# Rows normalised in place by ScalarE during the convolution, and statistics spread over two routing batches

### Which function is being tuned?

```python
x = x + _L0_attn_ref(_layernorm(x), ...)
x = x + _L0_xattn_ref(ctx_2048, ctx_2048, _layernorm(x), ...)     # the convolution, in two groups of 8 sequences
x = x + _L0_ffn_ref(_layernorm(x), ...)                           # routing, then the experts

def _layernorm(x, axis=-1, eps=1e-05):
    m = jnp.mean(x, axis=axis, keepdims=True)
    v = jnp.var(x, axis=axis, keepdims=True)
    return (x - m) / jnp.sqrt(v + eps)

# _L0_ffn_ref
logits = hs @ router_gate.T
probs = jax.nn.softmax(logits.astype(jnp.float32), axis=-1)
topk_scores, topk_idx = jax.lax.top_k(probs, TOP_K)
topk_scores = topk_scores / jnp.sum(topk_scores, axis=-1, keepdims=True)
order = jnp.argsort(topk_idx.T.reshape(-1))
# each expert multiplies the normalised rows of the tokens that chose it,
# and the weighted result is added to the token's row
```

### What does the change do?

In the second group of the convolution, GpSimd computes the reciprocal roots of the first 16 tiles at the group's start, and with them -mean x root; ScalarE normalises the 16 tiles in place, one in each of the heads 10 to 25, after their sums have been stored; SP stores them to `xn_rows` in four pieces of 1 MB. Routing's first 16 tiles are therefore transposed straight from `x_res`, and VectorE's normalisation, with its buffers and stores, is left for the last 16. The statistics of these 16, which VectorE computed ahead of routing's first batch, stand between the small steps of the first two batches, and GpSimd's reciprocal root for them stands ahead of the second batch's scatters. Five of the eight loads of expert weights no longer wait for a normalised tile.

```diff
--- before.py
+++ after.py
@@ -1026,12 +1026,18 @@
             x2_rstd_step = sem("x2_rstd_step")
             x2_rstd = sem("x2_rstd")
             x2_stored = sem("x2_stored")
+            x2_normal = sem("x2_normal")
+            x2_rows_stored = sem("x2_rows_stored")
             w_down_load = sem("w_down_load")
 
 
             Y_START, PRODS_START, XT_START, X2_START = TAP_BUFS, 2, 2, 8
             Z_START, XT_DONE_START, HALVED_START = 2, 2, 2
             QUADS = SH // PAIR_BUFS
+            X2_FIRST_HEAD = 10
+            X2_STORE_TILES = 4
+            X2_ROW_STORES = GT // X2_STORE_TILES
+            xn_tiles = xn_rows.rearrange("(t p) e -> p t e", p=P)
 
 
             Z_ORDER = list(range(0, GT, 2)) + list(range(1, GT, 2))
@@ -1088,6 +1094,12 @@
                             sp.wait_ge(y_ready, k * TAP_BUFS + (g * SH + r + 1 - TAP_BUFS + Y_START))
                             sp.dma_start(taps[r][:], skewed[ds(k * TAP_BUFS + r, 1), :, :].rearrange("o p c -> p (o c)"))\
                                 .then_inc(tap_load[r], 16)
+                        if g and k >= QUADS - X2_ROW_STORES:
+
+                            first = (k - (QUADS - X2_ROW_STORES)) * X2_STORE_TILES
+                            sp.wait_ge(x2_normal, first + X2_STORE_TILES)
+                            sp.dma_start(xn_tiles[:, first:first + X2_STORE_TILES, :],
+                                         x_res[:, first:first + X2_STORE_TILES, :]).then_inc(x2_rows_stored, 16)
 
             @block.gpsimd
             def _(pool):
@@ -1129,12 +1141,18 @@
 
                         reciprocal_sqrt(pool, all_rstd[:, GT:NT], all_moments[:, GT:NT, 1], var_eps[:, GT:NT],
                                         newton[:, GT:NT], c_rstd_step, 0, c_rstd, passed)
+                    else:
+
+                        pool.wait_ge(x2_moments, GT)
+                        reciprocal_sqrt(pool, all_rstd[:, 0:GT], all_moments[:, 0:GT, 1], var_eps[:, 0:GT],
+                                        newton[:, 0:GT], x2_rstd_step, 0, x2_rstd, passed)
+                        wait_apart(pool, x2_rstd, 1, passed)
+                        pool.tensor_tensor(newton[:, 0:GT], all_moments[:, 0:GT, 0], all_rstd[:, 0:GT], ALU.mult)\
+                            .then_inc(x2_rstd, 1)
+                        wait_apart(pool, x2_rstd, 2, passed)
+                        pool.tensor_scalar(newton[:, 0:GT], newton[:, 0:GT], -1.0, None, ALU.mult).then_inc(x2_rstd, 1)
                     quads(pool, lambda k, r: head_step(g, k, r))
                     fold(g, QUADS - 1, PAIR_BUFS - 1)
-
-                pool.wait_ge(x2_moments, GT)
-                reciprocal_sqrt(pool, all_rstd[:, 0:GT], all_moments[:, 0:GT, 1], var_eps[:, 0:GT],
-                                newton[:, 0:GT], x2_rstd_step, 0, x2_rstd, passed)
 
             @block.tensor
             def _(pe):
@@ -1219,11 +1237,22 @@
                     act.wait_ge(prods_ready, k * PAIR_BUFS + (r + g * SH + 1 - 2 + PRODS_START))
                     ring_of(q_ring[r % 2], q_g, k * PAIR_BUFS + r).then_inc(q_ring_ready, 1)
 
+                def normalise_x2(t):
+
+                    if t == 0:
+                        act.wait_ge(x2_rstd, 3)
+                        act.wait_ge(x2_stored, 16)
+                    act.activation(x_res[:, t, :], x_res[:, t, :], ACT.Identity, bias=newton[:, t:t + 1],
+                                   scale=all_rstd[:, t:t + 1]).then_inc(x2_normal, 1)
+
                 def head_step(g, k, r):
                     if not (is_int(k, QUADS - 1) and r + 1 >= PAIR_BUFS):
                         turn_q(g, *head_at(k, r, 1))
                     if not (is_int(k, QUADS - 1) and r + PAIRS_AHEAD >= PAIR_BUFS):
                         turn_ctx(g, *head_at(k, r, PAIRS_AHEAD))
+                    t = k * PAIR_BUFS + r - X2_FIRST_HEAD
+                    if g and 0 <= t < GT:
+                        normalise_x2(t)
 
                 for g in range(2):
                     act.wait_ge(ctx_load, 16 * g + 16)
@@ -1341,6 +1370,7 @@
         ROW_BUFS = 6
         AHEAD = 5
         ROUTE_OPS = 24
+        N_ROUND = GT // (2 * BATCH)
 
 
         LAST_ROUND = RING - 1
@@ -1554,7 +1584,8 @@
                 sp.dma_start(w_router[:], router_t.rearrange("(c p) n -> p c n", p=P)).then_inc(router_load, 16)
                 for e in range(NE):
 
-                    sp.wait_ge(n_ready, e * BATCH + 1)
+                    if e > NE // 2:
+                        sp.wait_ge(n_ready, (e - NE // 2) * BATCH + 1)
                     for half in range(2):
                         if e:
 
@@ -1572,7 +1603,7 @@
                     sp.wait_ge(pairs_scattered[par], ROUNDS * BATCH * TOP * 16)
 
                 for par in range(2):
-                    sp.wait_ge(n_stored[par], ROUNDS * BATCH * 16)
+                    sp.wait_ge(n_stored[par], (ROUNDS - N_ROUND) * BATCH * 16)
 
                 def load_pairs(kk, r, last):
                     n = tile_no(kk, r)
@@ -1611,11 +1642,11 @@
 
                 pool.affine_select(out=before_b[:], in_=ones_b[:], compare_op=ALU.is_gt, fill=0.0, base=0,
                                    pattern=[[1, P]], channel_multiplier=-1).then_inc(m_consts, 1)
-                pool.wait_ge(m_moments, GT)
-                reciprocal_sqrt(pool, all_rstd[:, GT:NT], all_moments[:, GT:NT, 1], var_eps[:, GT:NT], newton[:, GT:NT],
-                                m_rstd_step, 0, m_rstd, passed)
-
                 def scatter_pairs(k, par, last):
+                    if first_round(k) and par == 1:
+                        pool.wait_ge(m_moments, GT)
+                        reciprocal_sqrt(pool, all_rstd[:, GT:NT], all_moments[:, GT:NT, 1], var_eps[:, GT:NT],
+                                        newton[:, GT:NT], m_rstd_step, 0, m_rstd, passed)
                     wait_apart(pool, pair_rows_ready, batch_no(k, par) + 1, passed)
                     for i in range(BATCH):
                         for s in range(TOP):
@@ -1663,7 +1694,8 @@
 
                 pool.wait_ge(tiles_known, 1)
                 for par in range(2):
-                    pool.wait_ge(n_stored[par], ROUNDS * BATCH * 16)
+                    pool.wait_ge(n_stored[par], (ROUNDS - N_ROUND) * BATCH * 16)
+                pool.wait_ge(x2_rows_stored, X2_ROW_STORES * 16)
                 for r in range(AHEAD):
                     gather(0, r)
                 pool.wait_ge(x2_stored, X2_STORES * 16)
@@ -1675,12 +1707,13 @@
 
                 def n_transposes(k, par, i):
                     t = batch_no(k, par) * BATCH + i
-                    pe.wait_ge(n_ready, t + 1)
+                    if t >= GT:
+                        pe.wait_ge(n_ready, t - GT + 1)
 
                     pe.wait_ge(nt_kept, t + 1 - 2 + NT_START)
+                    rows = xn_c[par * BATCH + i][:] if t >= GT else x_res[:, t, :]
                     for c in range(EC):
-                        last = pe.transpose(ps_x[:, i % 2, c * P:c * P + P], xn_c[par * BATCH + i][:, c * P:c * P + P],
-                                            ident[:])
+                        last = pe.transpose(ps_x[:, i % 2, c * P:c * P + P], rows[:, c * P:c * P + P], ident[:])
                     last.then_inc(nt_done, 1)
 
                 def logits(k, par, i):
@@ -1799,6 +1832,8 @@
 
 
                     act.wait_ge(x2_stored, stored_by(e))
+                    if e < NE // 2:
+                        act.wait_ge(x2_rows_stored, X2_ROW_STORES * 16)
                     for half in range(2):
                         act.wait_ge(w_half_load[half], e * 16 + 16)
                         act.activation(w_gu_hi[:, ds(e, 1), 2 * half:2 * half + 2, :].rearrange("p o c f -> p (o c) f"),
@@ -1813,8 +1848,9 @@
                     for i in range(BATCH):
                         t = batch_no(k, par) * BATCH + i
                         buf = par * BATCH + i
-                        act.wait_ge(n_ready, t + 1)
-                        act.dma_start(xn_view[:, ds(t, 1), :], xn_c[buf][:].unsqueeze(1)).then_inc(n_stored[par], 16)
+                        if t >= GT:
+                            act.wait_ge(n_ready, t - GT + 1)
+                            act.dma_start(xn_view[:, ds(t, 1), :], xn_c[buf][:].unsqueeze(1)).then_inc(n_stored[par], 16)
                         act.wait_ge(nt_done, t + 1)
                         act.activation(xt_c[i % 2][:], ps_x[:, i % 2, :], ACT.Copy).then_inc(nt_kept, 1)
                         if i == 1 and not (first_round(k) and par == 0):
@@ -1891,14 +1927,21 @@
                 def n_row(k, par, i):
                     t = batch_no(k, par) * BATCH + i
                     buf = par * BATCH + i
-                    if not first_round(k):
+                    if k > N_ROUND:
 
                         dve.wait_ge(nt_done, t + 1 - 2 * BATCH)
                         if i == 0:
 
-                            dve.wait_ge(n_stored[par], k * (BATCH * 16))
+                            dve.wait_ge(n_stored[par], (k - N_ROUND) * (BATCH * 16))
```

(23 more changed lines are left out.)

### What does the profiler show before the change?

The page is one execution under the profiler, slowest core; times in us unless marked ns, Lnnn a source line. Parts: engine busy times, 40 slices in busy tenths (PEclk is TensorE's granted clock), DMA queues, the critical chain, the costliest instruction groups (busy, mean ns, idle before and its releaser), DMA issues. The chain is left out here.

```text
span 1555.5 us, 30810 instructions
## 1 busy us (share of the span) xinstructions
PE 1437.6 (92%) x8785; PEld 1204.2 (77%) x8785; DVE 1124.3 (72%) x3220; ACT 852.9 (55%) x2149; POOL 643.3 (41%) x831
## 2 busy tenths in 40 slices
PE   5899999999999999968999799996882999999997
PEld 5788888888888888756777677776881888888885
DVE  5788888888888887755888888888664555555553
ACT  3877777777877777743222322220331555555554
POOL 2011111111111111125888468873665455555553
PEclk9999999999999999979999999997555999999999
DMA  7544344343444443636221341113783465566663
GB/s 201 126 108 107 97 107 102 100 104 98 105 104 109 110 110 93 203 147 221 56 55 49 136 149 55 55 42 122 179 217 96 78 114 104 103 107 108 110 110 52
DMA packets 89429, 172.89 MB, mean 111 GB/s; under 512 B 26032, under 2 KB 26032, under 8 KB 88240
## 3 DMA queue, kind: packets, MB, share of 16 engines
q1 hardware_dynamic: 59696, 115.12, 27.5%
q0 software_dynamic: 17952, 35.54, 12.9%
q10 hardware_dynamic: 11616, 20.27, 4.5%
HBM read 77.84 MB, written 44.53 MB: 79 GB/s over the span
## 5 line engine op out<-in xcount | busy, mean ns | idle before, releaser
L1165 PE MATMUL ps_y<-pairs,taps 128*128 128x288 f32 x1280 | 313.2, 408 | 7.8 <-DVE prods L1299 5.6
L1165 PEld LDWEIGHTS ps_y<-pairs,taps 128*128 128x128 f32 x1280 | 243.6, 191 | 77.0 <-issue 7.3
L871 ACT ACTIVATE probs<-neg_scores,neg_max 128x256 f32<-128x256 f32 x512 | 255.4, 505 | 22.3 <-DVE neg_max L675 22.1
L675 DVE CUSTOM_DVE_ANT_0 neg_scores<-ps_scores,alibi 128x256 f32<-128x256 f32 x512 | 194.7, 417 | 77.8 <-PE ps_scores L538 60.2
L2072 DVE TENSOR_TENSOR down_lo<-w_down,down_hi 128x1024 fp32r<-128x1024 f32 x71 | 87.1, 1226 | 130.9 <-ACT down_hi L1856 130.9
L1658 POOL DMA_INDIRECT out<-y_row,back x71 | 111.8, 1575 | 150.2 <-DMA out<-y_row,back 103.5
L881 ACT ACTIVATE probs_t<-ps_probs_t 128x512 f32<-128x512 f32 x208 | 124.1, 597 | 86.7 <-PE ps_probs_t L549 86.6
L549 PE MATMUL ps_probs_t<-ident,probs 128*128 128x128 f32 x1024 | 155.0, 274 | 5.6 <-ACT probs L871 5.5
L1204 ACT ACTIVATE q_ring<-q_g 128x512 f32<-128x512 f32 x64 | 40.2, 630 | 218.4 <-DVE ps_y L1292 206.4
L419 POOL COPY inv_wide<-inv_sum 128x512 f32<-128x512 f32 x32 | 18.8, 615 | 310.0 <-DVE inv_sum L691 310.0
L549 PEld LDWEIGHTS ps_probs_t<-ident,probs 128*128 128x128 f32 x1024 | 122.0, 141 | 17.3 <-ACT probs L871 7.4
(11 more groups left out here) (206 smaller groups left out, 3698.7 us busy)
## 6 DMA issues: line engine op xcount, KB each, us to landing
q_stack<-q_hi SPq DMA_DIRECT2D x128, 128.0 KB, 2.3
k_stack<-k_hi SPq DMA_DIRECT2D x128, 128.0 KB, 2.3
taps<-kernel_pad SPq DMA_DIRECT2D x64, 256.0 KB, 3.0
x_in<-in_x SPq DMA_DIRECT2D x16, 512.0 KB, 3.6
q_stack<-q_lo SPq DMA_DIRECT2D x64, 128.0 KB, 2.3
k_stack<-k_lo SPq DMA_DIRECT2D x64, 128.0 KB, 2.3
x_rows<-x_mid SPq DMA_DIRECT2D x16, 512.0 KB, 3.1
ctx_g<-in_ctx_t SPq DMA_DIRECT2D x2, 4096.0 KB, 13.2
```

Of the source, the lines that this page charges most:

```text
L675: last = dve.tensor_tensor_reduce(neg_scores[h % 2][:, tt, :], ps_scores[h % 2][:, tt, :], alibi[h % 2][:, P - P * tt:P - P * tt + T], -Q_ ...
L871: last = act.activation(probs[h % 2][:, tt, :], neg_scores[h % 2][:, tt, :], ACT.Exp, bias=neg_max[par][:, h, tt:tt + 1], scale=-1.0, accu ...
L1165: last = pe.matmul(ps_y[par][:, lc, :].rearrange("p (b q) -> p b q", b=GB)[:, :, 0:PAIRS], taps[r][:, block_cols:block_cols + P], pairs[r] ...
```

### How long did it take before?

| what | value |
|---|---|
| median of 3 runs | 1554.98 us (1554.39 to 1557.47) |
| profiled execution | 1557.24 us, span 1555.5 us |
| TensorE busy | 1437.6 us, 92% |
| VectorE busy | 1124.3 us, 72% |
| ScalarE busy | 852.9 us, 55% |
| GpSimd busy | 643.3 us, 41% |
| second group of the convolution | about 882 to 1067 us |
| routing | about 1068 to 1190 us |
| busy share of the 16 DMA engines, 950 to 1000 us / 1110 to 1150 us | 0.18 / 1.05 to 1.11 |

### What happened to the run time?

Slower: a run takes 0.51% more time than it did.

The changed kernel takes 1564.69 us (median of 8 runs, 1559.64 to 1566.41); the kernel before took 1555.99 us beside it (8 runs). The ratio estimated from these runs is 1.0051, with a 95% interval of 1.0036 to 1.0065: slower by half a per cent. The two medians are 8.70 us apart. The profiled execution took 1564.71 us, with a span of 1563.0 us.

A forecast was written before the change was run, and what follows sets the result against it. GpSimd's 64 scatters were taken to bound routing: +5.5 us root, +2.5 us statistics, -6.3 us waits, +1.7 us; with 1 us in the convolution, +2 us or a little more, 1557 us; range 1552.5 to 1560.5 us.

The forecast's parts named there:

- What bounds routing: Routing: GpSimd's 64 scatters of pair rows end last, from 1093.41 to 1187.09 us, 93.7 us.
- The waits should go, worth 6.3 us: Routing: moving 4 MB of row stores to idle DMA removes GpSimd's four waits for VectorE, 7.5 us together: -6.3 us.
- The root on GpSimd's path, +5.5 us: Routing: the second half's reciprocal square root now stands between the first and second batch of scatters: +5.5 us.
- The statistics between the small steps, +2.5 us: Routing's first two batches: 16 statistics of 0.66 us among VectorE's small steps delay the first scatter by 2.5 us.
- a start that the prediction took as fixed: Start of routing: it hangs on the router's weights and stays.
- One microsecond in the convolution: Convolution's second group: GpSimd's about 6.3 us of work before the fourth head's pairs holds TensorE back by 1 us.

### Why the prediction missed: the waits stayed

The prediction was 1557 us, within a few tenths of a per cent of the kernel before, with a range of 1552.5 to 1560.5 us. The kernel took 1564.69 us beside 1555.99 us for the kernel before, a ratio of 1.0051. The main cause of the loss is the square root of the second half's statistics, and the statistics themselves, that the change put into the first two batches of routing. With only these two moved, and no rows, the kernel before takes 1564.93 us, a ratio of 1.0057; with only the rows moved, it takes 1554.05 us, a ratio of 0.9989. Beside 1555.66 us for the kernel before, these two parts are +9.3 us and -1.6 us; the prediction had +8.0 us and -6.3 us. So the larger part of the miss is the gain that did not come.

- **What bounds routing: right.** GpSimd's 64 scatters set the end. The last is issued 7.39 us later than before, and the span is 7.5 us longer.
- **The waits should go, worth 6.3 us: the step that failed.** The prediction took GpSimd's idle spells for VectorE before (7.5 us together: 2.57, 2.02 and 2.57 us, and one ordinary gap) for the price of the 4 MB of row stores that the change moves, and crossed them off. But only the first of the three was a wait for rows that the change moves (tiles 12 to 15); the other two were for stores of tiles 16 to 23, which stay in routing. And behind the row stores stood another transfer. In the kernel before, the chain of work that ended last ran through three row stores of 10.0 to 10.5 us between 1112 and 1150 us; with the rows moved and everything else as before, it runs through three loads of expert weights of 10.0 to 12.3 us there. Idle spells of 3.85 and 1.02 us stay in that run, so the move shortens them by about 2 us. In the whole change they are 4.45 and 2.55 us, 7.3 us in all with an ordinary gap, the second of them behind such a load. The moved stores had run mostly where there was room, 14 of the 16 issued by 1104.77 us: the share of the DMA engines fell from 0.56 to 0.03 between 1090 and 1110 us, and only from 1.08 to 0.92 between 1110 and 1150 us, where the waits arise. There the stores of the second group's sums to out run beside the expert weights and the remaining rows. With these 4 MB left out, the changed kernel's scatters wait 0.6 us for VectorE instead of 7.3 us.
- **The delay comes back as a new wait.** The prediction treated the late second batch as a shift that shorter waits would pay for. But the pair rows have two buffers, and the fourth batch now waits 5.28 us on VectorE for the second batch's scatters to land. In the trace of the changed kernel, the chain of work that ended last runs from the root through the second batch's scatters into this wait. With four buffers the wait is gone and the kernel takes 1560.69 us, a ratio of 1.0029 instead of 1.0051, a difference at the edge of the noise; part of it comes back as waits of 3.54 and 5.13 us for row stores.
- **The root on GpSimd's path, +5.5 us: the right mechanism, sized too small.** The prediction took its length from another stage. From the first batch's first scatter to the second's it takes 18.22 us instead of 10.56 us, 7.66 us more. Two of the root's 14 instructions took 1.23 and 0.98 us instead of 0.22 us, beside VectorE's splitting of the expert weights from 1107.63 to 1110.01 us. With the rows moved, the statistics ahead and only the root between the batches, the ratio is 1.0030.
- **The statistics between the small steps, +2.5 us: about right for the first scatter, but not its whole price.** The first scatter came 1.53 us later, although TensorE began routing 0.8 us earlier (1073.36 instead of 1074.18 us, as the router's weights landed sooner), a start that the prediction took as fixed. So the steps cost about 2.4 us. Not in the sum was that TensorE waits for each of these two batches' choices, 2.57 and 2.79 us instead of 0.20 and 0.18 us, so that the second batch is held back twice. With the rows moved, the root cut to one instruction and the statistics left spread, the ratio is 1.0015, 0.26% above the rows moved alone on another chip.
- **One microsecond in the convolution: 0.3 us.** The second group's last matmuls begin 0.48 us later than before, its first ones 0.18 us. TensorE's gapless run of 600 matmuls took 147.33 us instead of 147.22 us, with ScalarE's 16 rows and the 4 MB of stores beside it.

For routing, the prediction's terms were 2.5 + 5.5 - 6.3 = +1.7 us (with the microsecond for the convolution +2.7 us, which makes 1557.7 us rather than 1557); for the same three, the trace has 1.53 + 7.66 - 1.80 = +7.39 us. The 1.80 us are not the waits: these stayed, while the 64 scatters together were busy for 66.3 us instead of 68.2 us. Before, five scatters took 1.76 to 1.96 us, each beside a VectorE split of expert weights; after, two did, and one split ran beside the root, where it counts in the 7.66 us.

### What carries over to other kernels?

Work put into an in-order engine's stream is paid for when that engine's later work sets the end of the stage: before spreading something to fill gaps, see whether its old place was free. Here it was: in the kernel before, the root ended at 1088.11 us, and GpSimd then stood idle for 5.30 us until the first scatter. Before a wait for a transfer is crossed off, see which transfer it is, and which one ends next behind it: two of the three waits here were for stores that the change does not move, and loads of expert weights took the row stores' place on the chain. Taking bytes out of a neighbouring stretch with room left the waits where they were; leaving out 4 MB that run at the same time removed them. A late producer also reaches its consumers through the reuse of double buffers, two batches later, which a sum of one engine's durations doesn't show.

### What did the runs show of the hardware?

A VectorE `tensor_tensor` over 128x1024 elements, with both inputs in SBUF, slows GpSimd beside it. The root's small instructions took 1.23 and 0.98 us while one ran, 0.22 us otherwise. The page "SBUF — State Buffer" of the Trainium skill, section "Who interferes with whom", states that such an instruction contends with GpSimd's reads, and the trace agrees. The same section of the Trainium skill infers that it does not hold up the making of DMA descriptors on GpSimd. The scatter that was issued 0.3 us after VectorE's split began in the kernel before (1103.97 us) took 1.78 us instead of 0.97 us, and the one at 1142.47 us, 1.3 us after the start of the fourth split, took 1.96 us; the two issued 0.03 us after a split began (1128.25 and 1141.19 us) took 0.97 us. Spans on GpSimd are rough, but a scatter as a whole is held up beside such an instruction. Whether what is held up is the making of its descriptors, which would go against the inference, or the reading of its places from SBUF is not shown.
